# Attention scores of two layers in two fp16 parts, two heads in the halves of the array

## The diff under test

In the rotary and the latent layer q and k are split into two fp16 parts instead of three bf16 ones. A head then needs 48 rows (three products) and two more for the maximum, so even heads lie on partitions 0 to 49 and odd heads on 64 to 113. The maximum score of a step takes the head of the other half (`h ^ 1`). The exponentials get three PSUM banks and the maxima two. To keep the parts in fp16's range, powers of two are worked out from the largest weight at the beginning of each of the two layers, q and k are scaled by them, and the exponential takes the scale back. The third part, its subtraction on GpSimd, its copy on ScalarE, and two of the four steps that split the maxima are gone. The decay layer keeps its form.

```diff
+    PART = BF16 if decay else F16
+    NP, ROWS, MS, WRITES = (3, 96, 4, 3) if decay else (2, 48, 2, 2)
+    SIDES = 1 if decay else 2
...
-    A_RING = 2 if decay else 3
+    A_RING = 2
+    B_RING = 2 if decay else 3
...
+            QS = sb("QS", [64 + 50, 1, 2, 4, S], F16)
+            KS = sb("KS", [64 + 50, 1, 2, 4, S], F16)
...
+            if not decay:
+                eng.tensor_tensor(parts_of(nb, j)[:, 1, :], fc[:, j % 2, :], parts_of(nb, j)[:, 0, :],
+                                  ALU.subtract).then_inc(r1_done, 1)
+                return
...
+        def head(of, v, c, hh, cols, rows):
+
+            if decay:
+                return of[0:rows, v, c, hh, cols]
+            return of[64 * (hh % 2):64 * (hh % 2) + rows, v, c, hh // 2, cols]
+
+        def tile_and_head(a):
+
+            qt, h = divmod(a, 4)
+            return (qt, h) if decay else (qt, h ^ 1)
+
+        EXP_ROWS = 99 if decay else 50
...
+                    for side in (0, 64):
+                        sp.dma_start(KS[side + 48:side + 50, 0, c, :, :],
+                                     onesrow[0:2, :].unsqueeze(1).to_broadcast([2, 4, S])).then_inc(ones_spread, 16)
...
+                if not decay:
+                    twice = src_parts[:, 0:1, :].to_broadcast([P, 2, S])
+                    sp.dma_start(rows[:, 0:2, :], twice if o == "k" else src_parts[:, 0:2, :]).then_inc(written, 16)
+                    last = 1 if o == "k" else 0
+                    sp.dma_start(rows[:, 2:3, :], src_parts[:, last:last + 1, :]).then_inc(written, 16)
+                    return
...
+                        if not decay:
+                            rows = rows_of(nb, o, c, v).rearrange("p (i a t) -> p a i t", a=2, t=S)
+                            for side in range(2):
+                                sp.dma_start(to[64 * side:64 * side + 48, 0, c, h0 // 2:h0 // 2 + 2, :],
+                                             rows[:, side, h0 // 2:h0 // 2 + 2, :]).then_inc(grp_loaded[grp], 16)
+                            continue
...
+                if not decay:
+                    for side in range(2):
+                        sp.dma_start(QS[64 * side + 48:64 * side + 50, 0, c, h0 // 2:h0 // 2 + 2, :],
+                                     mT[4 * side:4 * side + 4, :]).then_inc(rows_loaded, 16)
+                    return
...
-                c, (qt, h) = grp // 2, divmod(a, 4)
+                c, (qt, h) = grp // 2, tile_and_head(a)
...
-                pe.matmul(psA[:, A_BANK[k], :], QS[0:96, 0, c, hh, qt * P:(qt + 1) * P],
-                          KS[0:96, NV - 1, c, hh, :], start=True, stop=True).then_inc(a_ready, 1)
+                pe.matmul(psA[:, A_BANK[k], :], head(QS, 0, c, hh, slice(qt * P, (qt + 1) * P), ROWS),
+                          head(KS, NV - 1, c, hh, slice(0, S), ROWS), start=True, stop=True).then_inc(a_ready, 1)
...
-                if not (isinstance(b, int) and b * 64 + s < 2):
-                    pe.wait_ge(exp_done, b * 64 + (s - 1))
+                if b * 64 + s >= B_RING:
+                    pe.wait_ge(exp_done, b * 64 + s - B_RING + 1)
...
-                    last = pe.matmul(psB[:, s % 2, :], KS[:, 0, c, hh, keys], QS[:, 0, c, hh, :], start=True, stop=True)
+                    last = pe.matmul(psB[:, (b * 64 + s) % B_RING, :], head(KS, 0, c, hh, keys, EXP_ROWS),
+                                     head(QS, 0, c, hh, slice(0, S), EXP_ROWS), start=True, stop=True)
...
+                if not decay and name == "xT1":
+                    pe.wait_ge(w_tops, 2)
+                    pe.transpose(psB[0:2, 0, 0:P], wtop[:, :], ident[:, :]).then_inc(tops_turned, 1)
+                if not decay and name == "k0":
+                    pe.wait_ge(ones2_set, 1)
+                    pe.wait_ge(tops_masked, 1)
+                    pe.matmul(psB[:, 1, 0:2], ones2[:, :], diag[:, :], start=True, stop=True).then_inc(tops_spread, 1)
...
+                    if not decay and tag == "pre":
+                        act.wait_ge(scales_ready, 1)
                     if biased:
-                        ins_ = act.activation(f[:, slot, :], psM[:, m, :], ACT.Identity, bias=kb[:, n:n + 1])
+                        ins_ = act.activation(f[:, slot, :], psM[:, m, :], ACT.Identity, bias=kbs[:, n:n + 1],
+                                              scale=sc[:, 0:1])
...
-                    act.activation(probs[:, (b * 16 + kk) % PSLOTS, h, :], psB[:, s % 2, :], ACT.Exp, scale=scale).then_inc(
-                        exp_done, 1)
+                    act.activation(probs[:, (b * 16 + kk) % PSLOTS, h, :], psB[:, (b * 64 + s) % B_RING, :], ACT.Exp,
+                                   scale=scale if decay else unscale[:, 0:1]).then_inc(exp_done, 1)
...
-                            if MIDDLE_AT[j] == s:
+                            if decay and MIDDLE_AT[j] == s:
...
                 else:
-                    dve.tensor_reduce(mx[:, grp % 2, qt, h:h + 1], psA[:, A_BANK[k], :], AX.X, ALU.max).then_inc(a_done, 1)
+                    place = 2 * (h % 2) + h // 2
+                    dve.tensor_reduce(mx[:, grp % 2, place, qt:qt + 1], psA[:, A_BANK[k], :], AX.X, ALU.max).then_inc(a_done, 1)
...
+                if not decay:
+                    sides = mx[:, grp % 2, :, :].rearrange("p (a i) t -> p a (i t)", a=2)
+                    dve.tensor_scalar(mp[:, :, 0, :], sides, -1.0 / ONES_ROW, None, ALU.mult).then_inc(ms_done, 1)
+                    dve.wait_ge(ms_done, n * MS + 1)
+                    dve.scalar_tensor_tensor(mp[:, :, 1, :], sides, -1.0 / ONES_ROW, mp[:, :, 0, :], ALU.mult,
+                                             ALU.subtract).then_inc(ms_done, 1)
+                    return
...
+            def scales():
+
+                dve.wait_ge(loaded_by["wk"], 16)
+                dve.tensor_reduce(wtop[:, 0:1], wk[:, :, :].rearrange("p c f -> p (c f)"), AX.X, ALU.max,
+                                  apply_absolute_value=True).then_inc(w_tops, 1)
+                other = wq[:, :, :].rearrange("p c f -> p (c f)") if project_q else kb[:, :]
+                dve.wait_ge(loaded_by["wq" if project_q else "kb"], 16)
+                dve.tensor_reduce(wtop[:, 1:2], other, AX.X, ALU.max, apply_absolute_value=True).then_inc(w_tops, 1)
+                dve.tensor_copy(identh[:, :], ident[:, :]).then_inc(identh_set, 1)
+                dve.wait_ge(tops_turned, 1)
+                link(dve.tensor_reduce(top2[:, :], psB[0:2, 0, 0:P], AX.X, ALU.max))
+                link(dve.tensor_scalar(top2[:, :], top2[:, :], 2.0 ** -60, None, ALU.max))
+                link(dve.tensor_scalar(top2[:, :].bitcast(I32), top2[:, :].bitcast(I32), 0x7F800000, None, ALU.bitwise_and))
+                dve.tensor_scalar(diag[:, :], ident[0:2, 0:2], top2[:, 0:1], None, ALU.mult).then_inc(tops_masked, 1)
+                dve.wait_ge(tops_spread, 1)
+                link(dve.tensor_copy(power[:, :], psB[:, 1, 0:2]))
+                if project_q:
+                    link(dve.reciprocal(inverse[:, :], power[:, :]))
+                    link(dve.scalar_tensor_tensor(unscale[:, :], power[:, 0:1], scale / 64.0, power[:, 1:2], ALU.mult, ALU.mult))
+                    dve.tensor_scalar(sc[:, :], inverse[:, :], 8.0, None, ALU.mult).then_inc(scales_ready, 1)
+                    return
+                link(dve.scalar_tensor_tensor(power[:, 0:1], power[:, 1:2], 1.0 / D, power[:, 0:1], ALU.mult, ALU.max))
+                link(dve.reciprocal(inverse[:, 0:1], power[:, 0:1]))
+                link(dve.tensor_scalar(unscale[:, :], power[:, 0:1], scale * 2.0 ** -10, None, ALU.mult))
+                link(dve.tensor_scalar(sc[:, 0:1], inverse[:, 0:1], 2.0 ** -4, None, ALU.mult))
+                dve.tensor_scalar(kbs[:, :], kb[:, :], sc[:, 0:1], None, ALU.mult).then_inc(scales_ready, 1)
...
-                            if MIDDLE_AT[j] + 1 == s:
+                            if decay and MIDDLE_AT[j] + 1 == s:
...
             for t in range(4):
                 normalise(0, t)
+            if not decay:
+                scales()
```

More of the change, by code:

```diff
@@ L49 @@
 XPLACES = 3
+ONES_ROW = 32768.0
 RANKED = [range(0, 1), range(1, 2), range(2, 4), range(4, 6), range(6, 8)]
@@ L1212, in mha_layer @@
     ASIDE_AT = 5
-    A_RING = 2 if decay else 3
+    A_RING = 2
+    B_RING = 2 if decay else 3
     A_BANK = [a % A_RING for a in range(63)] + [1]
     A_LAST = [max(i for i in range(-64, a) if A_BANK[i % 64] == A_BANK[a]) for a in range(64)]
-    ROW_DMAS = NV
+    ROW_DMAS = NV * SIDES
     PSLOTS = 3 if decay else 2
@@ L1268, in sem @@
             return nc.alloc_semaphore(f"{g['layer']}_{name}")
-        psA = ctx.enter_context(nc.psum_tensor(f"{g['layer']}_scores_q", [P, 3, S], F32))
-        psB = ctx.enter_context(nc.psum_tensor(f"{g['layer']}_scores_k", [P, 2, S], F32))
+        psA = ctx.enter_context(nc.psum_tensor(f"{g['layer']}_scores_q", [P, 5 - B_RING, S], F32))
+        psB = ctx.enter_context(nc.psum_tensor(f"{g['layer']}_scores_k", [P, B_RING, S], F32))
```

(111 more changed lines are left out.)

2 lines of the change are left out of this document (1 added, 1 removed).

## What the kernel has to compute

```python
# rotary layer, x is [8, 512, 256] after a layer norm
qkv = (x @ Wqkv).reshape(b, l, 3, H, DH)
q = q * cos + rotate_half(q) * sin
k = k * cos + rotate_half(k) * sin
scores = jnp.einsum('bqhd,bkhd->bhqk', q, k) * DH ** (-0.5)
attn = jax.nn.softmax(scores, axis=-1)
out = jnp.einsum('bhqk,bkhd->bqhd', attn, v).reshape(b, l, d) @ Wo
...
# latent layer: the same, but q is x itself, and k and v come from a latent of width 128
k = (x @ w_dk + b_dk) @ w_uk + b_uk
```

## Where the time went without the edit

| what | us |
| --- | --- |
| median of 3 runs | 2963.04 |
| profiled execution | 2958.76 |
| its span in the trace | 2957.0 |
| TensorE (PE) busy | 2495.2 (84%) |
| VectorE (DVE) busy | 2031.6 (69%) |
| ScalarE (ACT) busy | 1601.2 (54%) |
| GpSimd (POOL) busy | 850.0 (29%) |

### Its profile

How to read it: one execution, slowest core, us unless ns; L and a number is a source line. 1 busy time by engine, 2 the same in 40 slices (tenths; PEclk the granted TensorE clock), 3 DMA queues, 4 the chain that set the end, 5 groups by cost and what they waited for, 6 DMA issues and landing times. The chain is left out here.

```text
span 2957.0 us, 42513 instructions
## 1 busy us (share of the span) xinstructions
PE 2495.2 (84%) x13800; PEld 1262.1 (43%) x13800; DVE 2031.6 (69%) x5246; ACT 1601.2 (54%) x3058; POOL 850.0 (29%) x777
## 2 busy tenths in 40 slices
PE   5799999997676999999857787588679999996598
PEld 2344444443552333333346455355423333333365
DVE  5788888885648888888563444666488888874343
ACT  2477776776533766666653333454247777774122
POOL 0333222220242333333024300544233334312211
PEclk7799999999896999999989898699879999997799
DMA  7665655650263332323026101554343232323332
GB/s 242 188 187 176 185 177 175 183 172 37 71 215 121 108 98 89 110 93 97 12 83 215 48 1 70 199 193 178 119 141 107 87 97 87 108 66 117 116 133 83
DMA packets 217234, 368.47 MB, mean 125 GB/s; under 512 B 21801, under 2 KB 173100, under 8 KB 212280
## 3 DMA queue, kind: packets, MB, share of 16 engines
q1 hardware_dynamic: 201480, 316.35, 33.6%
q0 software_dynamic: 15536, 49.41, 4.9%
HBM read 189.05 MB, written 176.23 MB: 124 GB/s over the span
## 5 line engine op out<-in xcount | busy, mean ns | idle before, releaser
L1804 DVE CUSTOM_DVE_ANT_0 decay_junk<-decay_scores_q,decay_corr 128x512 bf16<-128x512 f32 x512 | 338.2, 685 | 107.5 <-PE decay_scores_q L1541 105.7
L1807 DVE TENSOR_REDUCE rope_mx<-rope_scores_q 128x1 f32<-128x512 f32 x512 | 333.7, 684 | 90.5 <-PE rope_scores_q L1541 90.2
L1721 ACT ACTIVATE decay_probs<-decay_scores_k 128x512 f32<-128x512 f32 x512 | 294.5, 597 | 186.0 <-PE decay_scores_k L1560 152.1
L1721 ACT ACTIVATE rope_probs<-rope_scores_k 128x512 f32<-128x512 f32 x512 | 294.6, 600 | 166.9 <-PE rope_scores_k L1554 165.7
L1807 DVE TENSOR_REDUCE latent_mx<-latent_scores_q 128x1 f32<-128x512 f32 x512 | 330.1, 683 | 69.6 <-PE latent_scores_q L1541 69.2
L1721 ACT ACTIVATE latent_probs<-latent_scores_k 128x512 f32<-128x512 f32 x512 | 294.9, 600 | 151.4 <-PE latent_scores_k L1554 149.7
L1541 PE MATMUL decay_scores_q<-decay_KS,decay_QS 96*128 96x512 bf16 x512 | 204.0, 399 | 36.5 <-DVE decay_mx L1804 23.4
L1541 PE MATMUL rope_scores_q<-rope_KS,rope_QS 96*128 96x512 bf16 x512 | 201.0, 395 | 21.5 <-DVE rope_mx L1807 13.0
L1541 PE MATMUL latent_scores_q<-latent_KS,latent_QS 96*128 96x512 bf16 x512 | 200.8, 394 | 20.7 <-DMA latent_QS<-latent_parts_dram 11.5
L1554 PE MATMUL latent_scores_k<-latent_QS,latent_KS 99*128 99x512 bf16 x512 | 196.8, 386 | 6.0 <-ACT latent_probs L1721 3.6
L1554 PE MATMUL rope_scores_k<-rope_QS,rope_KS 99*128 99x512 bf16 x512 | 197.1, 387 | 4.5 <-ACT rope_probs L1721 2.7
(11 more groups left out here) (428 smaller groups left out, 5356.1 us busy)
## 6 DMA issues: line engine op xcount, KB each, us to landing
decay_KS<-decay_parts_dram SPq DMA_DIRECT2D x64, 384.0 KB, 5.0
decay_QS<-decay_parts_dram SPq DMA_DIRECT2D x64, 384.0 KB, 6.0
decay_parts_dram<-decay_parts SPq DMA_DIRECT2D x56, 384.0 KB, 3.1
experts3x_w<-in_w_dram SPq DMA_DIRECT2D x16, 1024.0 KB, 11.6
weight_parts<-experts3x_w SPq DMA_DIRECT2D x8, 2048.0 KB, 7.9
experts4x_w<-weight_parts SPq DMA_DIRECT2D x8, 2048.0 KB, 7.9
decay_parts_dram<-decay_parts SPq DMA_DIRECT2D x56, 256.0 KB, 3.2
experts_xin<-dispatched SPq DMA_DIRECT2D x96, 128.0 KB, 2.9
```

The costliest lines, as they stand in the source:

```text
L1721: act.activation(probs[:, (b * 16 + kk) % PSLOTS, h, :], psB[:, s % 2, :], ACT.Exp, scale=scale).then_inc(exp_done, 1)
L1804: dve.tensor_tensor_reduce(junk[:, a % 2, :], psA[:, A_BANK[k], :], corr[:, qt, :], 1.0, -3.0e38, ALU.mult, ALU.max, mx[:, grp % 2, qt, h: ...
L1807: dve.tensor_reduce(mx[:, grp % 2, qt, h:h + 1], psA[:, A_BANK[k], :], AX.X, ALU.max).then_inc(a_done, 1)
```

## On the chip

Change in run time: +1.3%.

The changed kernel takes 3002.69 us (median, 2994.04 to 3006.16) against 2962.4 us before: a ratio of 1.0134, 95% interval 1.0119 to 1.0149. It is 1.3% slower; the forecast was 2856 us. The profiled execution took 3019.56 us, the longest of nine (2994.04 to 3019.56); its span is 3017.8 us against 2957.0.

A forecast was written before the change was run, and what follows sets the result against it. TensorE was taken to bound the rotary layer (98.43 of 100 us), the bound then moving to VectorE. From 2962.4 us, some 115 us gained and 8 us of openings lost gave 2856 us, range 2810 to 2910.

The forecast's parts named there:

- the halves overlap: Rotary layer: a step's two scores, in opposite array halves, run side by side, saving 0.22 us of TensorE a step.
- VectorE would become the bound: Rotary layer: a step needs about 0.82 us on TensorE and 0.835 on VectorE, so the bound moves to VectorE.
- about two thirds: Rotary and latent layers: share of the ceiling expected as gain, 115 us, after in-order issue, two maximum banks and changeovers.
- ceiling of 175 us: Most the change could gain: 21% of 474 us in the rotary layer plus 16% of 474 us in the latent.
- discount of the last third: Part of the ceiling not expected as gain, for in-order TensorE, two maximum banks, rotations on VectorE and changeovers.
- slower case: Halves do not overlap; changeovers and the lost bank add some 0.03 us to 900 steps: about 2995 us; slower 0.06.
- ScalarE's work as only falling: Work taken from ScalarE and GpSimd, with the halved part transfers, was held to be off the path.
- The sum: Forecast's reckoning from step needs: 115 us gained of some 175, 8 us lost in the two layers' openings, giving 2856 us.
- The opening's chain of scales: Start of each of the two layers: a serial chain for the scales, estimated to cost 4 us each, 8 in all.

## Afterwards

### Why the prediction was wrong

**The main cause.** The third PSUM bank of the maxima was given to the exponentials, and with two banks TensorE and VectorE stop each other. It is the largest cause that a run shows by itself. The kernel before with only that done took 3013.86 us instead of 2960.81, 53 us more; the changed kernel with three maximum banks again took 2972.21 instead of 3002.69 us. TensorE takes the program in order: a maximum score that waits for a bank holds the exponential scores and value sums behind it too, and VectorE then waits for its next score. At 1217.11 us of the changed kernel's profile such a score had held TensorE for 1.82 us, with no other matmul in between. In 200 us of the rotary layer the weight loads of the maximum scores waited for VectorE for 5.3 us before, 31.9 after, 27.6 with the banks alone, and 2.4 in the changed kernel with the third bank given back. VectorE stood idle ahead of the maxima for 34.8 us before, 44.2 after, 42.8 with the banks alone, and 37.8 with the third bank given back. The Trainium skill, TensorEngine Tiling (Array Packing), section "PSUM Bottleneck", says that tiling speeds up TensorE but not the emptying of PSUM, which may become the bottleneck; here the trace agrees: a maximum takes 684 to 685 ns before and after.

**Right: the halves overlap.** The two scores of most steps start 0.00 to 0.01 us apart after the change and were 0.22 us apart before. The conclusion from it, that VectorE would become the bound and a step would shrink from 1.06 to some 0.84 us, was wrong: a rotary batch of 64 steps took 71.2 us, and 68.2 before.

**The step that failed: "about two thirds" of a ceiling of 175 us.** The prediction expected a gain of 115 us. It named the two maximum banks and the changeovers between halves and the full array, and took both as a discount of the last third. The banks alone are worth 53 us in the kernel before, and 60 us in the changed kernel once its exponential is short (3003.35 against 2943.08 us). With the third bank and the short exponential put back, the gain was still only 18 us (2943.08 against 2960.81 us). So of the 147 us between forecast and result these two make up 60, and the other 87 lie in the changeovers, the clock and the mean bound below.

**The changeovers were mis-sized.** The prediction's slower case put changeovers and the lost bank together at 0.03 us a step. The traces show about 0.09 us from a score in a half of the array to fp32 work on the full array (0.22 to 0.31 us between starts), 0.20 us from a fp32 projection back to scores (0.86 to 1.06), and some 0.12 us from four fp32 transposes back to scores (0.44 to 0.46 against 0.56 to 0.59). The value sums and the transposes of the maxima, which use only some of the array's columns, started 0.31 us after a score before the change too, and lose nothing. A rotary batch has 24 pieces of the first kind, 16 half projections and 8 transposes of the fp32 kind: an estimated 24 x 0.09 + 16 x 0.20 + 8 x 0.12 = 6.3 us, 0.10 us a step, against a saving of at most 64 x 0.22 = 14.1 us a batch. A step with half a projection takes 1.39 us after and 1.30 before, although its scores overlap. With all heads in one half, so without overlap, rotary batches at full clock took 73.6 us against 68.2 before, 5.4 us more and near the estimate; with the halves, three maximum banks and a short exponential they took 68.9, of which an estimated 2.8 us are the clock's (8 us of each batch at 1.2 GHz, priced below). So in the rotary layer the overlap brings some 7 us a batch and pays for its own changeovers and about 2 us more. The Trainium skill, TensorEngine Tiling (Array Packing), section "Key Properties", says that a change of the tiling mode drains TensorE; the longer spacings agree with it. That a drain is all of the 0.20 us was not tried separately; nor was the scores' change from bf16 to fp16.

**Missed: the exponential got longer.** The factor became a column of SBUF, and an exponential went from 600 to 688 ns. The prediction counted ScalarE's work as only falling. With two maximum banks this cost nothing (3003.35 us with a constant factor, 3002.69 with the column); with three it cost 2972.21 - 2943.08 = 29 us. The Trainium skill, ScalarE: Activation LUTs, section "What ACT_TABLE_LOAD costs", states about 93 ns for each such column operand; the trace agrees with 88 ns.

**Missed: the clock fell.** The sum has no term for TensorE's clock. Between the first and the last exponential of the two layers TensorE ran at 1.2 GHz for 7 us before, 20 us with the two banks alone, 108 us in the changed kernel, and 77 us with the third bank and a short exponential put back. In the rotary batches 1 to 6 of the changed kernel each fall came at step 50. Ahead of one of them TensorE stood still for 1.82 us up to 1217.11 us, and from about 1217.8 us the granted clock was 0.50. A value sum then kept the next score back for 1.86 us instead of 1.00. Batches of one kernel show the price: 69.6 us without a fall and 72.0 to 72.1 with 6.8 us at 1.2 GHz; in the changed kernel with three maximum banks 67.4 and 69.8. That is about 0.35 us for each us, an estimate of 35 us for the 101 us more in the changed kernel's profile. That profile is of the longest execution (3019.56 us, mean granted clock 0.902); the shortest took 2994.04 us at 0.912, so a usual one pays somewhat less. As a cause of the result the clock is thus of the size of the banks, but it is an estimate from the traces, and no run kept the clock up.

**A mean bound is not the bound of every step.** The sum compared the mean needs of a step, 0.82 us on TensorE and 0.835 on VectorE. The needs lie in different steps. With the third bank and the short exponential put back (2943.08 us), steps 0 to 29 of a rotary batch, full of projections, took 1.175 us and did not move when the maxima were taken over half the keys and fell from 686 to 421 ns. In one such stretch TensorE was busy for 33.3 of 35.2 us and VectorE for 27.4. Steps 30 to 63 did move: in a latent batch without a fall of the clock from 0.940 to 0.879 us. VectorE has a hand in these and none in the others, and an engine's slack in one half of the batch is no use in the other.

**What stays open.** Why the clock falls in some batches and not in others of the same kernel: it fell after pauses of TensorE, but with maxima over half the keys it stayed at 1.00 in rotary batches 1 to 6 although TensorE was busy for no more of the time (90% to 93% of windows of 100 us, against 92% to 94% with whole maxima). How the 87 us that are left with both faults put right split between changeovers, clock and mean bound is known by estimates alone. The opening's chain of scales is not seen as a loss: with the third bank and a constant factor the first rotary exponential starts within 0.5 us of where it did before. In the changed kernel's profile it starts 10.7 us later, but 8.0 us of that are there at the end of the decay layer, which the change leaves as it was.

### What to carry to other kernels

When a change frees the busiest engine, look at how many buffers it leaves to the engine that comes next: with an in-order TensorE, a PSUM bank taken from the consumer that is nearly the bound can cost more than halved matmuls bring. Count the places where small-tile and full-array matmuls alternate and price each from starts in a timeline; they can eat the overlap. Compare the engines' needs stretch by stretch, not as means over a batch. Before two traces are compared, set apart the batches in which the granted clock fell.

### What the runs showed of the hardware

- TensorE's clock can stay low while TensorE is never idle: with all scores in one half of the array, one after the other, it was granted 0.50 (1.2 GHz) from 960 to 1120 us with TensorE 100% busy in the records, and then rose to 1.00 under the same kind of work.
- In the changed kernel with three maximum banks and the exponential's factor as a number, the clock fell to 0.50 right after steps with pauses: TensorE was busy for 1.44 and 1.30 us of two stretches of 2 us, and then had 0.50 for some 7 us. The windows of TensorE in that kernel:

```profile
1194.00:1196.00 2.00, 1.44 (x11) 1.00 0.16 49
1196.00:1198.00 2.00, 1.30 (x10) 1.00 0.45 148
1198.00:1200.00 2.00, 1.74 (x11) 0.50 0.00 0
1200.00:1202.00 2.00, 2.00 (x10) 0.50 0.00 0
1202.00:1204.00 2.00, 2.00 (x12) 0.50 0.04 8
```

- A column operand lengthens other ScalarE instructions as well: taking k of the latent layer went from 682 ns with a bias column to 771 ns with a bias and a scale column.
